# Listing the early expert blocks after five token blocks instead of six

## The edit

The early list is made after five token blocks. Its candidates are the six levels of 384 rows that five blocks can fill, times eight experts: 48 instead of 88. Its parts move to the places of the last token block and the one before it, and its entries are split over two parts. The first expert block's weights are copied at place -3, its transposes run at place -1, into another PSUM bank, and each expert step stands two places sooner on TensorE and up to three on ScalarE and VectorE. The loads and the weight copies wait only for those up products that still read the columns they overwrite. The first block's back-transposition moves from step (2, 1) to (3, 0).

```diff
-EARLY, EARLY_FROM = 6, 6
+EARLY, EARLY_FROM = 6, 5
+EARLY_FLAT = EARLY_FROM * BLK // XB * E1
...
         if part == 0:
             dve.wait_ge(S["place_step"], PLACES * EARLY_FROM)
...
-            return place if woven and 0 <= place < WOVEN else None
+            return place if woven and -nf < place < WOVEN else None
...
-            EARLY_LIST, LATE_LIST = (4, 5, 6), (LAST_PLACE + 1, LAST_PLACE + 3)
+            EARLY_LIST, LATE_LIST = (3 - nf, 0, 1, 3), (LAST_PLACE + 1, LAST_PLACE + 3)
...
-                    if woven and i == NB - 1 and j in EARLY_LIST:
-                        early_list(dve, then, S, EARLY_LIST.index(j))
+                    before_last = (i - NB + 1) * nf + j
+                    if woven and before_last in EARLY_LIST:
+                        early_list(dve, then, S, EARLY_LIST.index(before_last))
...
-        B_UP, B_OUT, B_BACK, B_XT = (0, 1, 2, 3), (4, 7), 5, 6
+        woven = before["weave"]
+        B_UP, B_OUT, B_BACK = (1, 2, 0, 3), (4, 7), 5
+
+        def turn_bank(b):
+
+            return 3 if woven and b < 2 else 6
...
-        PE_AT = {2 + n: [n] for n in range(14)}
-        LAGGING = {2: [0], 5: [1, 2], **{6 + n: [3 + n] for n in range(10)}}
+        BACK_AT = {(b + 2, 1): [b] for b in range(SPARSE)}
+        if woven:
+            BACK_AT.update({(2, 1): [], (3, 0): [0]})
+        UPS_BEFORE = {0: 5, 2: 7, 5: NB}
+        TURN_AT, WEIGHTS_AT = -1, -3
+        PE_AT = {TURN_AT: [0], **{1 + n: [1 + n] for n in range(14)}}
+        LAGGING = {0: [0], **{2 + n: [1 + n] for n in range(13)}}
...
-                sp.wait_ge(before["sent"][a], 16 * 2 * BT * (EARLY_FROM // 2) if woven else ALL_SENT)
-            if woven:
-                sp.wait_ge(before["up_done"], NB * NF2)
+                sp.wait_ge(before["sent"][a], 16 * 2 * BT * ((EARLY_FROM + 1 - a) // 2) if woven else ALL_SENT)
             for b in range(SPARSE):
+                if woven and b in UPS_BEFORE:
+                    sp.wait_ge(before["up_done"], UPS_BEFORE[b] * NF2)
...
                 if woven and b == 0:
+                    pe.wait_ge(before["g_copied"], NB)
+                if woven and b == 2:
                     pe.wait_ge(before["place_step"], PLACES * (NB - 2) + 3)
...
+                if woven and b == 0:
+                    pe.wait_ge(before["hid_done"], NB * NF2)
+                if woven and b == 0 and j == Q - 1:
+                    pe.wait_ge(S["xl_done"], 2)
...
-                if woven:
-                    dve.wait_ge(before["up_done"], NB * NF2)
                 now_is[0] = expert(0)
                 up_weights(0, now_is[0])
...
-                if place == 0:
+                if place == WEIGHTS_AT:
                     first_weights()
```

More of the change, by code:

```diff
@@ L920, in build, with taken_wide, split_entries @@
     list_room = later[:, 2304:3072]
-    full, rank = (list_room[:, k * FLAT:(k + 1) * FLAT] for k in range(2))
-    among = list_room[:, 2 * FLAT:(2 + EARLY) * FLAT]
+    full, rank = (list_room[:, k * EARLY_FLAT:(k + 1) * EARLY_FLAT] for k in range(2))
+    among = list_room[:, 2 * EARLY_FLAT:(2 + EARLY) * EARLY_FLAT]
+    some, order = (list_room[:, 4 * EARLY_FLAT + k * FLAT:4 * EARLY_FLAT + (k + 1) * FLAT] for k in range(2))
+    gone = list_room[:, 3 * EARLY_FLAT:4 * EARLY_FLAT]
     flat, level, found_at = (listing[:, k] for k in range(3))
     flat_i, level_i = (list_ints[:, k] for k in range(2))
-    by_level = [P, LEVELS, E1]
     def leveled(w):
         return w.rearrange("p (k e) -> p k e", e=E1)
-    def taken_wide():
-        return taken[:].unsqueeze(1).to_broadcast(by_level)
-    def list_entries(dve, then, S, at, n):
+    def taken_wide(n):
+        return taken[:].unsqueeze(1).to_broadcast([P, n // E1, E1])
+    def split_entries(dve, then, n):
         then(dve.tensor_scalar(level_i[:, 0:n], flat_i[:, 0:n], 3, None, ALU.logical_shift_right))
@@ L937, in list_entries, with enter_entries @@
         then(dve.scalar_tensor_tensor(found_at[:, 0:n], level[:, 0:n], -float(E1), flat[:, 0:n], ALU.mult, ALU.add))
+    def enter_entries(dve, then, S, at, n):
         then(dve.tensor_scalar(level[:, 0:n], level[:, 0:n], float(XB - E1 * REGION), None, ALU.mult))
@@ L946, in early_list @@
             dve.wait_ge(S["place_step"], PLACES * EARLY_FROM)
-            then(dve.scalar_tensor_tensor(leveled(full), taken_wide(), -float(XB), leveled(starts[:]), ALU.add, ALU.is_ge))
-            then(dve.tensor_tensor_scan(rank, onesb[:, 0:1].to_broadcast([P, FLAT]), full, 0.0, ALU.mult, ALU.add))
+            then(dve.scalar_tensor_tensor(leveled(full), taken_wide(EARLY_FLAT), -float(XB), leveled(starts[:, 0:EARLY_FLAT]),
+                                          ALU.add, ALU.is_ge))
+            then(dve.tensor_tensor_scan(rank, onesb[:, 0:1].to_broadcast([P, EARLY_FLAT]), full, 0.0, ALU.mult, ALU.add))
         elif part == 1:
-            then(dve.tensor_tensor(among.rearrange("p (n f) -> p n f", n=EARLY), rank.unsqueeze(1).to_broadcast([P, EARLY, FLAT]),
-                                   iota[:, 0:EARLY].unsqueeze(2).to_broadcast([P, EARLY, FLAT]), ALU.is_le))
-            then(dve.tensor_reduce(flat[:, 0:EARLY], among.rearrange("p (n f) -> p n f", n=EARLY), AX.X, ALU.add))
-        else:
-            then(dve.tensor_copy(flat_i[:, 0:EARLY], flat[:, 0:EARLY]))
-            list_entries(dve, then, S, 1, EARLY)
+            wide = among.rearrange("p (n f) -> p n f", n=EARLY)
+            then(dve.tensor_tensor(wide, rank.unsqueeze(1).to_broadcast([P, EARLY, EARLY_FLAT]),
+                                   iota[:, 0:EARLY].unsqueeze(2).to_broadcast([P, EARLY, EARLY_FLAT]), ALU.is_le))
+            then(dve.tensor_reduce(flat[:, 0:EARLY], wide, AX.X, ALU.add))
+        elif part == 2:
+            then(dve.tensor_copy(flat_i[:, 0:EARLY], flat[:, 0:EARLY]))
+            split_entries(dve, then, EARLY)
+        else:
+            enter_entries(dve, then, S, 1, EARLY)
     def late_list(dve, then, S, part):
@@ L960, in late_list @@
             dve.wait_ge(S["place_step"], PLACES * NB)
-            some, gone = among[:, 0:FLAT], among[:, FLAT:2 * FLAT]
-            then(dve.tensor_tensor(leveled(some), taken_wide(), leveled(starts[:]), ALU.is_gt))
+            then(dve.tensor_tensor(leveled(some), taken_wide(FLAT), leveled(starts[:]), ALU.is_gt))
             then(dve.scalar_tensor_tensor(gone, rank, float(EARLY), full, ALU.is_le, ALU.mult))
-            then(dve.tensor_tensor(some, some, gone, ALU.subtract))
-            then(dve.tensor_tensor_scan(gone, onesb[:, 0:1].to_broadcast([P, FLAT]), some, 0.0, ALU.mult, ALU.add))
-            then(dve.tensor_scalar(some, gone, lane[:], None, ALU.is_le))
+            then(dve.tensor_tensor(some[:, 0:EARLY_FLAT], some[:, 0:EARLY_FLAT], gone, ALU.subtract))
+            then(dve.tensor_tensor_scan(order, onesb[:, 0:1].to_broadcast([P, FLAT]), some, 0.0, ALU.mult, ALU.add))
+            then(dve.tensor_scalar(some, order, lane[:], None, ALU.is_le))
             then(dve.tensor_reduce(my_flat[:], some, AX.X, ALU.add))
@@ L974, in late_list @@
             then(dve.tensor_copy(flat_i[:, 0:n], src))
-            list_entries(dve, then, S, 1 + EARLY, n)
+            split_entries(dve, then, n)
+            enter_entries(dve, then, S, 1 + EARLY, n)
     def turn_list(pe, S):
@@ L2474, in there @@
             return 0 <= b < SPARSE
-        woven = before["weave"]
         ALL_SENT = 16 * 2 * BT * (NB // 2)
@@ L2479, in moe_experts @@
         COUNTED_AT = (SPARSE, 1)
-        PLACED_AT = [(SPARSE, 2), (SPARSE, 3)]
-        PE_AT = {2 + n: [n] for n in range(14)}
-        LAGGING = {2: [0], 5: [1, 2], **{6 + n: [3 + n] for n in range(10)}}
+        BACK_AT = {(b + 2, 1): [b] for b in range(SPARSE)}
[5 more added lines that the diff above has]
+        LAGGING = {0: [0], **{2 + n: [1 + n] for n in range(13)}}
         def woven_at(table, place, step):
@@ L2519, in turn @@
                 for t in range(XT):
-                    last = pe.transpose(cut_tiles(B_XT)[:, t, :], x_in[:, b % XSLOTS, t, 0:P], ident[:])
+                    last = pe.transpose(cut_tiles(turn_bank(b))[:, t, :], x_in[:, b % XSLOTS, t, 0:P], ident[:])
                 last.then_inc(S["xt_done"], 1)
@@ L2568, in step @@
                     count_all(pe, before)
-                if j == 1 and there(b - 2):
-                    back(b - 2)
+                for one in BACK_AT.get((b, j), ()):
+                    back(one)
             if place is not None:
@@ L2608, in next_high @@
                     act.wait_ge(S["up_done"], (b - 1) * Q)
-                act.activation(xb[:, b % 2, 0], cut(B_XT), ACT.Copy).then_inc(S["xh_done"], 1)
+                act.activation(xb[:, b % 2, 0], cut(turn_bank(b)), ACT.Copy).then_inc(S["xh_done"], 1)
             def step(b, j):
@@ L2650, in up_weights @@
                     dve.wait_ge(S["up_done"], (b - 1) * Q)
+                if woven and b < 2:
+                    dve.wait_ge(before["up_done"], (4 + 2 * b) * NF2)
                 for k in range(2):
```

(8 more changed lines are left out.)

## The computation

```python
def _L1_ffn_ref(x, Wg, W1, b1, W2, b2):
    ...
    logits = xt.astype(jnp.float32) @ Wg.astype(jnp.float32)
    gates = jax.nn.softmax(logits, axis=-1)
    idx1 = jnp.argmax(gates, axis=-1)
    ...
    idx2 = jnp.argmax(logits2, axis=-1)
    ...
    xe = xe.at[idx1, pos1].add(xt * keep1[:, None])
    xe = xe.at[idx2, pos2].add(xt * keep2[:, None])
    h = jax.nn.gelu(jnp.einsum('ecd,edf->ecf', xe, W1) + b1[:, None, :], approximate=False)
    ye = jnp.einsum('ecf,efd->ecd', h, W2) + b2[:, None, :]
    out = ye[idx1, pos1] * (w1 * keep1)[:, None] + ye[idx2, pos2] * (w2 * keep2)[:, None]
    return out.reshape(b, s, d)
x = x + _L1_attn_ref(_layernorm(x, axis=-1), L1_attn_P_q, L1_attn_P_k, L1_attn_P_v, L1_attn_P_o)
x = x + 0.5 * _L1_ffn_ref(_layernorm(x, axis=-1), L1_ffn_Wg, L1_ffn_W1, L1_ffn_b1, L1_ffn_W2, L1_ffn_b2)
```

## Where the time went without the edit

| | |
|---|---|
| median of 3 runs | 1631.77 us (1629.42 to 1632.21) |
| the profiled execution's own time | 1628.31 us |
| its span | 1626.6 us |
| PE busy | 1433.8 us, 88% |
| DVE busy | 1360.6 us, 84% |
| ACT busy | 1042.7 us, 64% |
| POOL busy | 854.8 us, 53% |

### Its profile

One profiled execution on the slowest core, in us unless ns is written; L12 is line 12 of the kernel. 1 busy time (PEld: TensorE's weight loads), 2 busy tenths in 40 slices (PEclk: granted clock), 3 DMA queues, 4 the chain that ended last, 5 costly groups with the idle time before them and its releaser, 6 DMA issues.

```text
span 1626.6 us, 28236 instructions
## 1 busy us (share of the span) xinstructions
PE 1433.8 (88%) x8282; PEld 1098.4 (68%) x8284; DVE 1360.6 (84%) x3934; ACT 1042.7 (64%) x2323; POOL 854.8 (53%) x687
## 2 busy tenths in 40 slices
PE   4999998897999995999639999999999899979991
PEld 4877876664666662999527666666667666579891
DVE  7799998666777776888779999999999867878887
ACT  7544442365434334999668999999999832269891
POOL 5766663210143434477646666666666315556662
PEclk9999999999999997999869999999999999979996
DMA  9994001000011113222199910000000001122225
GB/s 192 167 171 64 1 5 31 2 1 1 15 46 32 33 46 93 56 76 74 53 196 165 162 36 1 1 1 1 1 1 2 1 8 37 39 68 79 70 56 156
DMA packets 156245, 91.08 MB, mean 56 GB/s; under 512 B 19541, under 2 KB 150950, under 8 KB 156096
## 3 DMA queue, kind: packets, MB, share of 16 engines
q1 hardware_dynamic: 142208, 70.33, 23.8%
q0 software_dynamic: 9664, 16.89, 3.2%
q10 hardware_dynamic: 4224, 2.10, 0.4%
HBM read 31.74 MB, written 60.53 MB: 57 GB/s over the span
## 4 chain that ended last, share of the span: by engine, by line
PE 66%; DVE 12%; ACT 9%; issue 5%; DMA 4%; POOL 3%; SPq 0%; DVEq 0%; POOLq 0%; ACTq 0%
PE psum L1557 8%; PE psum L3117 8%; PE psum L3142 5%; PE psum L704 5%; PE psum L705 4%; PE psum L706 4%; ACT psum L3223 4%; DVE psum L3243 3%; PE psum L3095 2%; PE psum L3096 2%; PE psum L3097 2%; PE psum L2543 2%; PE psum L2533 2%; PE psum L2531 2%; PE psum L2532 2%
## 5 line engine op out<-in xcount | busy, mean ns | idle before, releaser
L3223 ACT ACTIVATE psum<-psum,gate 128x128 f32<-128x128 f32 (+7 forms) x512 | 368.6, 729 | 33.5 <-DVE gate L3243 31.7
L3243 DVE CUSTOM_DVE_ANT_0 psum<-psum,cmask 128x128 f32<-128x128 f32 (+7 forms) x512 | 370.9, 790 | 12.9 <-PE psum L3117 11.6
L704 PE MATMUL psum<-xl,wreg 128*128 128x512 f32 x320 | 174.2, 545 | 2.7 <-ACT psum L3223 1.5
L1557 PE MATMUL psum<-raw_all,w 128*128 128x512 f32 x336 | 172.6, 595 | 3.9 <-DVE raw_all L1719 3.9
L2731 POOL DMA_INDIRECT answers<-ed,xl x90 | 106.2, 1180 | 67.1 <-DVE ed L2673 46.4
L705 PE MATMUL psum<-xh,wreg 128*128 128x512 f32 x320 | 126.8, 396 | 0.0
L706 PE MATMUL psum<-xh,wreg 128*128 128x512 f32 x320 | 126.7, 396 | 0.0
L3117 PE MATMUL psum<-hh,hl 64*128 64x384 f32 (+3 forms) x768 | 114.4, 375 | 12.7 <-ACT psum L3223 12.7
L3117 PE MATMUL psum<-spare_sets_room 64*128 64x384 f32 (+3 forms) x768 | 114.1, 367 | 12.1 <-ACT psum L3223 12.1
L2731 POOL DMA_INDIRECT answers<-row,xl x84 | 97.7, 1163 | 41.3 <-DVE row L2673 22.1
L1717 DVE SCALAR_TENSOR_TENSOR raw_all<-psum,hg 128x512 f32<-128x512 f32 x128 | 88.0, 689 | 33.7 <-PE psum L706 31.8
(11 more groups left out here) (495 smaller groups left out, 4215.2 us busy)
## 6 DMA issues: line engine op xcount, KB each, us to landing
rows<-blank SPq DMA_DIRECT2D x146, 258.0 KB, 7.7
xl<-rows SPq DMA_DIRECT2D x58, 193.5 KB, 2.5
raw_all<-answers SPq DMA_DIRECT2D x32, 256.0 KB, 4.2
w<-in_L_ffn_W_dram SPq DMA_DIRECT2D x16, 256.0 KB, 2.9
x<-in_L_attn_x_dram SPq DMA_DIRECT2D x4, 512.0 KB, 5.9
out_dram<-x ACTq DMA_DIRECT2D x8, 256.0 KB, 4.2
answers<-ed,xl POOLq DMA_INDIRECT x90, 2.5
answers<-row,xl POOLq DMA_INDIRECT x84, 2.5
```

What stands on the lines that cost most here:

```text
L704: pe.matmul(dst, wh, xl[:, blk(i)], start=start, stop=False)
L1557: pe.matmul(bank(B_OUT[i % 2]), col(dn, j), hidden[:, n % HID, :], start=(j == 0), stop=(j == nf - 1)).then_inc(S["dn_done"], 1)
L3223: return act.activation(src, src, ACT.Exp, bias=kept_at(arg, u, q, a), scale=-1.0, accum_out=kept_at(esum, u, q, a))
L3243: return dve.tensor_tensor_reduce(src, src, mask, 1.0, 3e38, ALU.add, ALU.min, kept_at(arg, u, q, a))
```

## Expected

It took waits, with no engine full, to set the order up to the last token block's placement and sending; 6 to 7 us less the steps' price was taken as 5: 1631.8 - 5 = about 1627 us, 1620.5 to 1632 in 8 of 10.

## Measured

Change in run time: -0.4%.

The changed kernel takes 1625.15 us (median of 14 runs, 1618.34 to 1629.08), the kernel before 1632.24 us in the same comparison (14 runs, 1627.21 to 1635.74). The ratio is 0.996, with a 95% interval of 0.9948 to 0.9972: 6.5 us less, between 4.6 and 8.5 us.

What follows compares the result with a forecast made beforehand.

Steps and rivals of the forecast that it cites:

- about 10 us of an earlier start: First expert block's transposes on TensorE: could run near 1414 us, about 10 us sooner, not all reaching the end.
- The add, 6 to 7 us sooner: Last token block's residual add on VectorE: no wait for the first load and less listing ahead, 6 to 7 us.
- 4 us of waiting for the load: VectorE, last token block: the residual add no longer waits some 4 us for the first expert load.
- 2 us of listing taken from VectorE's queue: VectorE just ahead of the last gate product: about 2 us of listing leave its queue.
- The price of the earlier steps, 1 us and part of two table loads: Ahead of last placement: two more VectorE expert steps, about 1 us; two more 1.28 us table loads, partly in path.
- The way to the slower side: Last token block's chain: loads (2.6 us) and steps (1 us) fall on it, add still waits; about 1635 us; slower 0.13.

## Looking back

### Why the prediction was right in its mechanism, and where a size was off

**The main cause.** The last token block's rows are numbered 3.68 us sooner (24.55 against 28.23 us after the last up product's last pass begins), because its residual add no longer stands on VectorE behind the first expert block's load. GpSimd then sends these rows and the first answers sooner, and the seventh expert block, whose load waits for those answers, starts 4.06 us sooner. That is the part of the 7.1 us between the medians (1632.24 and 1625.15 us) that the traces explain. With the early list kept but the first load, first weight copies and expert steps at their old times, the add was no sooner than before and the kernel took 1629.5 us, a ratio of 0.9994 to the kernel before; with the early list, load and weight copies kept and the expert steps at their old places, it took 1622.6 us, 0.9956, where the changed kernel has 0.996. A delay of 2.2 us on GpSimd ahead of the last token block's rows moved the seventh block by 2.2 us and the kernel to 1627.7 us, 0.9984; 24 transposes more on TensorE ahead of the seventh block left it at 1621.9 us, 0.9953.

**That an early load and not an early product pays.** The prediction said that of about 10 us of an earlier start not all would reach the end, and that the placement and sending of the last token block count. That held: the first transposes came 9.1 us sooner in the trace, the seventh block 3.8 us, and TensorE then waited 3.44 us for its rows.

**The add, 6 to 7 us sooner.** This is the term that was mis-sized: the add came 3.98 us sooner (8.40 against 12.38 us). The prediction added 4 us of waiting for the load and 2 us of listing taken from VectorE's queue. The wait was over-sized: in the trace of the kernel before, VectorE waits 2.84 us ahead of the split of the first block's rows. The listing gave 1.50 us at the last gate product (2.50 against 4.00 us), as the first block's weight copies moved ahead of it. And one term was not counted in the add: the split and the weight copies of the second expert block now stand ahead of it, and with the expert steps put back the add came another 1.34 us sooner. In that variant it came 5.32 us sooner than before: 2.84 us of waiting, 1.51 us at the gate product, and an estimated 0.9 us from the first weight copies, which left the stretch between gate product and add (between the last pick and the first operation of the placement there it needs 1.30 us before and 0.39 us in the variant). So the two savings do add up once the wait is gone. While the wait stays they do not: with the list moved alone, the last gate product came 3 us sooner and the add 0.24 us later.

**The price of the earlier steps, 1 us and part of two table loads.** From the add to the row numbers the changed kernel takes 16.15 us and the one before 15.85 us; by this pair the price is only 0.30 us. Against the run with the steps put back, 14.65 us, it is 1.50 us. The two more loads of 1.28 us are there: three against one in this stretch, of which two stand in the chain of waits, where there was one. VectorE waits 2.62 us for ScalarE where it waited 1.50 us. The Trainium skill, "ScalarE: Activation LUTs", section "What ACT_TABLE_LOAD costs", gives about 1283 ns for the load and about 2.66 us for a switch with its drain. The trace agrees with the load and not with the whole: the activation ahead of the load of 1424.26 us ends at 1424.24 us and the square root behind it starts at 1425.55 us, 1.31 us for the whole switch.

**The sum.** The prediction netted 5 us: a first term too large by 2 to 3 us, less a price part of which was already lost ahead of the add. That the two errors nearly cancel, and that 5 us lies between what the traces and what the medians show, is in part luck. The trace has 3.7 us at the row numbers and at the end of the experts; the medians have 7.1 us, the ratio 4.6 to 8.5 us. The time lies 1.85 us under the forecast.

**What stays open.** The shift that the traces show is smaller than what was timed. From the seventh block's start to the experts' end the traces of the two kernels and the four variants take between 126.9 and 131.0 us, with no order that follows the changes (129.2 before, 129.5 after). In this stretch TensorE now and then waits for a later block's load, 0.2 to 1.7 us each time and 0.2 to 3.2 us in sum (2.76 us before, 2.15 us after); without these waits 126.4 to 127.8 us are left. Whether the change also makes these later waits rarer, or the two profiled executions only fell apart by chance, one trace of each kernel can't tell.

**The way to the slower side** that the prediction named was that two table loads and the added steps fall on a chain whose add still waits. One load more did fall on it, but the add no longer waited for the first load.

### What to carry to other kernels

When work of the next stage is woven into the tail of this one, find what each engine's order puts behind a wait: here one DMA wait held the residual add, and with it everything that the rest of the next stage needed. Bringing the data forward was worth the gain; bringing the steps forward as well cost 2.8 us of placement in the traces, 1.34 us on VectorE ahead of the add and 1.50 us behind it. A saving ahead of a wait is worth nothing while the wait ends when it did (3 us at the gate product gave none at the add); it counts once the wait is gone, at the length that the trace gives for that engine's own wait, less the new work that is put in ahead.

### What the runs showed of the hardware

A wait of TensorE can cost more than its length. In the changed kernel TensorE waited 3.44 us for the seventh block's rows; the granted clock behind that was 0.50, the lower of its two levels (1.2 GHz against 2.4 GHz). In the kernel whose sixth block is transposed nine times over, so that 27 transposes and the products behind them came first and the wait was 1.72 us, it was 1.00. A window of the changed kernel behind that wait (width; PE, PEld, DVE, ACT, POOL busy with instructions; PEclk; DMA share; GB/s):

```profile
1459.50:1462.30 2.80, 2.73 (x10) 2.74 (x11) 0.00 (x0) 1.32 (x3) 1.97 (x2) 0.50 0.27 72
```

The same window of the kernel with the added transposes:

```profile
1460.50:1463.30 2.80, 2.79 (x16) 2.48 (x17) 0.65 (x2) 2.17 (x5) 2.19 (x3) 1.00 0.42 118
```

From the seventh block's transposes to the eighth's the first took 6.26 us (1459.57 to 1465.83) and the second 5.11 us (1460.51 to 1465.62): 1.15 us for the same work. The kernel before, which waited 0.22 us there, also has a clock of 1.00 and 5.11 us. The whole stretch to the experts' end bears this out: without the later waits for loads it took 126.4 us in the kernel before and 126.7 us with the added transposes, and 127.4 to 127.8 us in the other four traces, in which TensorE had waited 1.97 to 4.65 us and the clock in the 2.8 us behind that was 0.50 to 0.59. Whether the shorter wait or the transposes ahead of it kept the clock up is not shown.

The same send of GpSimd, the third of the first expert block's answers, took 2.40, 2.85 and 3.98 us to land in the kernel before, the changed one and the one with the added transposes. Each moves up to 128 rows of 512 bytes, 64 KB. The Trainium skill, "DMA: Bandwidth & Descriptors", section "Anatomy of one DMA — SWDGE (gpsimd) path", gives 2.0 us and the bytes at 436 GB/s, which would be an estimate of 2.15 us. The traces lie above it, and by up to 1.8 us.
